# Maximum pass over 65 rows, scores over 66, and expert tiles summed in the output instead of in a buffer of their own

## The chip, the cores and the metric

The kernel is one program on one core of a Trainium2 chip. The metric is the device time of one launch in microseconds (us). Engines are named as in the profile: PE is TensorE's matmul, PEld its weight load, DVE is VectorE, ACT is ScalarE, POOL is GpSimd, SP is SyncE, which here only issues DMAs. A q behind a name is that engine's DMA-issuing side.

## The reference

```python
x = x + tanh(g_xattn[0]) * xattn0(layernorm(x), ctx)          # 16 heads of 16, softmax over 256 keys
x = x + tanh(g_ffn[0])   * ffn0(layernorm(x))                  # 256 -> 1024 -> 256, ternary weights, relu
x = x + tanh(g_xattn[1]) * xattn1(layernorm(x), ctx, ctx, mask)  # as above with biases and a mask
# mixture of experts, top 2 of 8, on layernorm(x)
logits = einsum('bsd,ed->bse', z, w_router)
top_logits, idx = top_k(logits, 2)
h = gelu(einsum('eud,bsd->bseu', w_up, z) + b_up)              # 1024 hidden
y = einsum('edu,bseu->bsed', w_down, h) + b_down
x = x + tanh(g_ffn[1]) * sum_k(softmax(top_logits)[k] * y[idx[k]])
```

x is 16 batches of 256 tokens of 256 floats, so 4096 tokens, and every token goes to two experts.

## The kernel before, in words

Precise products are made of fp16 pairs (a high and a low part). For attention, each head's 16 query and key rows are stored four times below one another with high and low parts paired off, the "stack": 64 rows of the contraction for one head, `q_st` and `k_st`, written by eight DMAs a batch (`stack`, L1006 to L1014) from `qk_dram`.

**Main part** (from the start to about 1290 us). A head passes through `maximum` (L409: two matmuls over the 64 stack rows, L419, whose row maxima DVE takes at L671 or L676), later, when eight heads' maxima are there, through `shift` (the negated maxima are transposed on PE, L467, copied by DVE, L689, and put by a 4 KB DMA on SP's queue, L995, into row 64 of `q_st`; row 64 of `k_st` is all -1), then through `sum` (L423: two matmuls over 65 rows, L437, in layer 1 with the mask added by L436, ACT takes the exponential at L587), and for two heads at a time through `weigh` (L446, L458). A written plan of halves of 16 head slots says which batch's maxima, whose sums and which dense stages (projections, feed-forward, norms, `SLOTS`) stand in which slot; each engine walks the same plan in its own order. For each slot PE's order is `maximum` of a head, `sum` of a head, at every second slot a `weigh`, and then dense work. Eight steps of the plan (two batches each trip) run in a loop, the others are unrolled. SP's queue carries, in plan order, the store of q and k (L1003), the eight stack loads (L1014), the pieces of the expert weights (L1030, L1037), the shift row (L995) and the inputs.

A **prologue** block loads weights, fills constants and splits weights into pairs. There ACT's queue writes -1 to row 64 of layer 0's two `k_st` buffers with four DMAs (L1139), and behind them in ACT's own order stands the weight splitting (L1143), which DVE's splitting (L1178) waits for.

**Expert tiles.** In the main part each token's normalised row with its weight and its number are scattered by POOL (L978) into `sorted_dram`, sorted by expert. 39 tiles of 256 rows follow, in a software pipeline (`tile_loop`, L1334): at step t, PE transposes tile t+1 (L1380), multiplies tile t up (L1395, 48 matmuls) and tile t-1 down (L1409, 48 matmuls); ACT loads (L1424), casts (L1435) and takes the gelu (L1448, 16 for a tile); DVE makes low parts (L1475, L1481), adds the bias to the result (L1493), multiplies it by the token's weight (L1499) and makes its address (L1498); POOL scatters the two halves of the tile (L1462) into `y_dram`, which has two rows for every token, one for each of its experts. The weights of experts 0 and 1 are there at the start; one more is loaded (L985, two DMAs of 1 MB) with every tile.

**Final part** (from 1728 us): after the last scatter landed, `y_dram`'s two planes and `x3_dram` (the sum up to layer 1's attention) are loaded in eight pieces (L1521, L1523; the first pieces of x3 come early), added (L1538) and stored to the output (L1529).

Of the kernel before, what the change touches and what calls it, by code (L numbers as in the profile page):

```python
# [108 lines left out]
SPARE = 2  # L109
PAIR = 2  # L110
# [82 lines left out]
def build(nc, a, out):  # L193
# [5 lines left out]
    x3_dram = dram("x3_dram", [NTOK, D], F32)  # L199
    sorted_dram = dram("sorted_dram", [(NE + 1) * REGION, ROW], F32)  # L200
    y_dram = dram("y_dram", [2 * NTOK, D], F32)
# [194 lines left out]
    class Tensor(Idle):  # L396
# [12 lines left out]
        def maximum(self, u, head):  # L409

            pe, l, b = self.pe, u.layer, u.batch
            if head == 0:
                pe.wait_ge(s(f"stack_in{l}{b.par}"), b.pair(128, 128))
            if due(u.count(NH, head - 1)):
                pe.wait_ge(s("smax_done"), u.count(NH, head - 1))
            bank = s_ps[head % 2]
            q, k = q_st[l][b.par], k_st[l][b.par]
            for tt in range(TT):
                last = nc.tensor.matmul(bank[:, tt * T:(tt + 1) * T], q[0:64, head, tt * P:(tt + 1) * P],  # L419
                                        k[0:64, head, :], start=True, stop=True)  # L420
            last.then_inc(s("scores_ready"), 1)

        def sum(self, u, head):  # L423
# [4 lines left out]
            if head == 0 and l and b.trip is None and b.first < 2:  # L428
                pe.wait_ge(s(f"minus1_in{b.par}"), 32)
# [233 lines left out]
    class Vector(Idle):  # L663
# [65 lines left out]
        def dense(self, kind, what, b, use):  # L729
# [134 lines left out]
            elif what == "weights":  # L864
# [9 lines left out]
                for k in range(2):  # L874
                    rk = rows[b.par][k]
                    nc.vector.tensor_copy(rk[:, :, D:D + 1], weights[:, :, k:k + 1])
                    last = nc.vector.tensor_scalar(rk[:, :, D + 1:D + 2], target.unsqueeze(2), float(k * NTOK), None,
                                                   ALU.add)
# [109 lines left out]
    class Sync(Idle):  # L988
# [3 lines left out]
        def shift(self, u, g, use):  # L992
            self.sp.wait_ge(s(f"spare_read{use.bank}"), use.count())
            apart(self.sp, use.count())
            self.sp.dma_start(q_st[u.layer][u.batch.par][64:65, 8 * g:8 * g + 8, :], shift[g]  # L995
# [43 lines left out]
        def dense(self, kind, what, b, use):  # L1039
# [11 lines left out]
            elif what == "stack1":  # L1051
                self.stack(1, b)
                if b.trip is None and b.first < 2:

                    for g in range(2):
                        sp.dma_start(k_st[1][b.par][64:65, 8 * g:8 * g + 8, :], minus).then_inc(s(f"minus1_in{b.par}"), 16)
# [22 lines left out]
            elif kind == "post" and what == "out":  # L1079
                sp.wait_ge(s("var_postz"), b.lin(1, 1))  # L1080
                apart(sp, b.lin(1, 1))
                sp.dma_start(x3_dram.rearrange("(b c p) d -> b p c d", p=P, c=TT)[b.index], x3
# [12 lines left out]
    minus = keep("minus", [NH // 2, T], F16)  # L1095
    part = keep("part", [P, 2], F32)
# [6 lines left out]
    with nc.Block() as block:  # L1103
        @block.sync
        def _(sp):
# [16 lines left out]
            sp.wait_ge(s("minus_in"), 16 * 4)  # L1122

        @block.scalar
        def _(act):
# [22 lines left out]
        def _(pool):  # L1148
            nc.gpsimd.memset(minus, -1.0).then_inc(s("minus_made"), 1)
# [144 lines left out]
    y = [sb([P, TT, D], F32) for p in range(2)]  # L1294
    meta = [sb([P, TT, 2], F32) for p in range(2)]
    aim = [[keep(f"aim{p}{t}", [P, 1], I32) for t in range(TT)] for p in range(2)]


    CH = 4
    CHUNKS = NTOK // P // CH  # L1300
    EARLY = (ARENA - sb.at) // (CH * D)
    late_part = Carver(ARENA - EARLY * CH * D)
    x3_early = [late_part([P, CH * D], F32) for n in range(EARLY)]

    def chunked(ap):
        rows_of = ap.rearrange("(p r) d -> p (r d)", p=P)
        return lambda n: rows_of[:, n * CH * D:(n + 1) * CH * D]

    x3_src = chunked(x3_dram)
# [24 lines left out]
    def tile_loop(eng, step):  # L1334

        def at(n, trip=None):
            step(*[Tile(n + k, trip) if 0 <= n + k < TILES else None for k in (0, 1, -1)])
# [7 lines left out]
        for n in range(2 + 2 * trips, TILES + 1):  # L1345
# [6 lines left out]
    with nc.Block() as block:  # L1352
        @block.sync
        def _(sp):
# [7 lines left out]
            for e in range(FIRST_EXPERTS, NE):  # L1362
                sp.wait_ge(s("rows_turned"), e + 1)
# [53 lines left out]
        def _(act):  # L1417
# [9 lines left out]
            def step(t, after, prev):  # L1427
# [26 lines left out]
        def _(pool):  # L1454
            def step(t, after, prev):
# [120 lines left out]
```

## Time and profile before

| what | value |
|---|---|
| median of the runs shown | 1778.65 us (1777.86 to 1786.3, 3 runs) |
| profiled execution, its own time | 1783.26 us |
| its span, first to last instruction | 1781.5 us |
| mean granted TensorE clock | 0.921 of full speed |
| PE busy | 1531.8 us, 86% of the span |
| PE weight loads | 999.3 us, 56% |
| DVE, ACT, POOL busy | 1068.1, 806.5, 380.2 us |
| HBM traffic | 98 GB/s over the span |

The span is what the rows cover; 1.8 us lie around it. PE's weight loads overlap its matmuls. The busy share is a mean over three parts with different limits, so the rows below are of one stretch each.

### The profile page before, as it was taken

What the parts mean: (1) busy time and instruction counts of PE and PEld (TensorE: products, weight loads), DVE (VectorE), ACT (ScalarE), POOL (GpSimd) and SP (SyncE); (2) the same over time, 40 slices, a digit from 0 to 9 for tenths busy, and PEclk for the clock granted to TensorE, in tenths of its full rate; (3) what the DMA queues carried; (4) which work ended last, traced back from release to release, by engine and by line L of the source; (5) the groups of instructions that cost most, each with busy time, mean ns of one, the idle gap of its engine ahead of it and who ended that gap; (6) DMA issues with size and microseconds to landing.
All of it is one profiled execution on the core that took longest, in us unless ns stands there. A gap on an engine that the chain in (4) does not pass through costs nothing. (4 is left out here: it accounts for less than half of the span.)

```text
span 1781.5 us, 38459 instructions
## 1 busy us (share of the span) xinstructions
PE 1531.8 (86%) x12174; PEld 999.3 (56%) x12175; DVE 1068.1 (60%) x3305; ACT 806.5 (45%) x1761; POOL 380.2 (21%) x391
## 2 busy tenths in 40 slices
PE   1496799999799899989999999795489999999970
PEld 0243455555455455545555555362279999999970
DVE  2454567777577577767777777464434444444434
ACT  1043344554445445535455455251246666665540
POOL 2002212232223132322232222131201111111120
PEclk8578899999899999989999999795789999999995
DMA  7303765465544744627447444313657111111108
GB/s 191 52 25 69 134 113 90 103 118 93 115 90 90 132 73 102 118 73 132 90 101 132 78 101 85 72 43 66 229 193 259 53 46 48 47 48 42 47 11 318
DMA packets 171930, 179.07 MB, mean 101 GB/s; under 512 B 13133, under 2 KB 146831, under 8 KB 169616
## 3 DMA queue, kind: packets, MB, share of 16 engines
q1 hardware_dynamic: 149552, 140.71, 37.9%
q10 hardware_dynamic: 15424, 19.52, 3.7%
q0 software_dynamic: 6816, 17.06, 2.6%
q8 instruction: 80, 1.31, 0.3%
q14 instruction: 58, 0.48, 0.1%
HBM read 109.16 MB, written 65.41 MB: 98 GB/s over the span
## 5 line engine op out<-in xcount | busy, mean ns | idle before, releaser
L587 ACT ACTIVATE arena<-psum 128x512 f32<-128x512 f32 x512 | 307.4, 603 | 427.4 <-PE psum L437 425.1
L419 PE MATMUL psum<-arena 64*128 64x256 f16 x1024 | 209.7, 289 | 120.5 <-DMA arena<-qk_dram 62.4
L458 PE MATMUL psum<-arena 128*32 128x256 f32 x2048 | 282.3, 397 | 0.0
L676 DVE CUSTOM_DVE_ANT_0 psum<-psum,arena 128x256 f32<-128x256 f32 x512 | 206.3, 445 | 84.2 <-PE psum L419 79.6
L1448 ACT ACTIVATE arena<-psum,bu 128x256 f32<-128x256 f32 x624 | 232.1, 522 | 16.6 <-PE psum L1395 11.9
L437 PE MATMUL psum<-arena 65*128 65x256 f16 x1024 | 234.7, 283 | 0.0
L671 DVE TENSOR_REDUCE arena<-psum 128x2 f32<-128x512 f32 x256 | 173.0, 685 | 74.9 <-PE psum L419 73.3
L1395 PE MATMUL psum<-arena 128*128 128x256 f16 x1872 | 211.9, 273 | 0.1
L1409 PE MATMUL psum<-arena 128*128 x1872 | 210.6, 273 | 0.0
L910 POOL TENSOR_TENSOR arena<-arena,half_f 128x2 f32<-128x2 f32 x64 | 45.1, 704 | 713.2 <-DVE arena L712 713.1
L1395 PEld LDWEIGHTS psum<-arena 128*128 x1872 | 183.7, 98 | 21.8 <-issue 0.5
L1409 PEld LDWEIGHTS psum<-arena 128*128 128x128 f16 x1872 | 183.1, 98 | 21.3
L419 PEld LDWEIGHTS psum<-arena 64*128 64x128 f16 x1024 | 58.6, 96 | 237.6 <-issue 108.2
L1481 DVE TENSOR_TENSOR arena<-arena 128x512 f16<-128x512 f32 x156 | 108.0, 692 | 137.2 <-ACT arena L1448 137.2
L458 PEld LDWEIGHTS psum<-arena 128*32 128x32 f32 x2048 | 99.1, 112 | 112.0 <-issue 58.9
L1462 POOL DMA_INDIRECT y_dram<-arena,aim x78 | 75.9, 974 | 369.0 <-DVE arena L1499 357.1
L436 PE MATMUL psum<-arena,ident_b 128*128 128x256 bf16 x512 | 131.8, 282 | 1.5 <-DMA arena<-arena 1.4
L696 DVE TENSOR_TENSOR arena<-psum,arena 128x512 f16<-128x512 f32 x112 | 77.1, 689 | 88.1 <-ACT arena L655 87.1
L655 ACT ACTIVATE arena<-psum 128x512 f16<-128x512 f32 x112 | 66.7, 596 | 126.0 <-PE psum L475 73.3
L978 POOL DMA_INDIRECT sorted_dram<-rows,row_i x64 | 69.4, 1084 | 237.1 <-DVE row_i L898 149.5
L437 PEld LDWEIGHTS psum<-arena 65*128 65x128 f16 x1024 | 81.6, 99 | 61.4 <-issue 49.7
L485 PE MATMUL psum<-arena 128*128 128x256 f16 x768 | 103.6, 287 | 1.2 <-DVE arena L696 1.2
(148 smaller groups left out, 1922.1 us busy)
## 6 DMA issues: line engine op xcount, KB each, us to landing
arena<-qk_dram SPq DMA_DIRECT2D x256, 128.0 KB, 6.4
qk_dram<-arena SPq DMA_DIRECT2D x32, 512.0 KB, 3.2
split_dram<-arena SPq DMA_DIRECT2D x32, 512.0 KB
arena<-split_dram SPq DMA_DIRECT2D x16, 1024.0 KB, 6.9
arena<-sorted_dram ACTq DMA_DIRECT2D x39, 264.0 KB, 3.0
arena<-in_x SPq DMA_DIRECT2D x32, 256.0 KB, 3.1
arena<-in_w_up SPq DMA_DIRECT2D x16, 512.0 KB, 9.7
arena<-in_w_down SPq DMA_DIRECT2D x16, 512.0 KB, 9.5
```

Of the source, the lines that this page charges most:

```text
L419: last = nc.tensor.matmul(bank[:, tt * T:(tt + 1) * T], q[0:64, head, tt * P:(tt + 1) * P], k[0:64, head, :], start=True, stop=True)
L436: nc.tensor.matmul(bank[:, kt * T:(kt + 1) * T], ident_b, mask[:, 1, kt, :], start=True, stop=False)
L437: last = nc.tensor.matmul(bank[:, kt * T:(kt + 1) * T], k[0:65, head, kt * P:(kt + 1) * P], q[0:65, head, :], start=not l, stop=True)
L458: ins = nc.tensor.matmul(dst, va[:, kt, head, :], probs[head % 4][:, kt, :], start=kt == 0, stop=kt == TT - 1)
L485: last = nc.tensor.matmul(bank[:, m * T:(m + 1) * T], w[:, i, dt, m * P:(m + 1) * P], act[:, j, dt, :], start=n == 0, stop=n == len(terms) ...
L587: nc.scalar.activation(rr(probs[head % 4], "p a b -> p (a b)"), st_ps[head % 2], ACT.Exp, scale=DH ** -0.5).then_inc(s("probs_ready"), 1)
L671: last = nc.vector.reduce_max(smax[0][:, :, head:head + 1], bank, X)
L676: last = nc.vector.tensor_tensor_reduce(bank[:, tt, :], bank[:, tt, :], mask[:, 0, tt, :], 1.0, 3.0 * MASKED, ALU.add, ALU.max, smax[1][:, ...
L1395: last = nc.tensor.matmul(up_bank(c)[:, m * TILE:(m + 1) * TILE], rr(w_exp, "p e w i f -> p e (w i f)")[:, e, (i * DT + dt) * FF + ft * P: ...
L1409: last = nc.tensor.matmul(y_bank(p)[:, tt * D:(tt + 1) * D], g[p][:, i, ft, tt * P:(tt + 1) * P], rr(w_exp, "p e w i f -> p e (w i f)")[:, ...
L1448: last = nc.scalar.activation(to, up_bank(c)[:, m * TILE:(m + 1) * TILE], ACT.Gelu, bias=rr(bu, "p e f -> p (e f)")[:, bass.ds(e * FT + ft ...
L1481: nc.vector.tensor_tensor(g[t.par][:, 1, 2 * c:2 * c + 2, :], g_f[c % 2], g[t.par][:, 0, 2 * c:2 * c + 2, :], ALU.subtract).then_inc(s("g_ ...
```

## The change

Row numbers and places in the attention:

```diff
+ZERO_ROW, SHIFT_ROW = 64, 65
         def maximum(self, u, head):
             if head == 0:
                 pe.wait_ge(s(f"stack_in{l}{b.par}"), b.pair(128, 128))
+                if l and b.trip is None and b.first < 2:
+                    pe.wait_ge(s(f"minus1_in{b.par}"), 16 * 6)
...
-                last = nc.tensor.matmul(bank[:, tt * T:(tt + 1) * T], q[0:64, head, tt * P:(tt + 1) * P],
-                                        k[0:64, head, :], start=True, stop=True)
+                last = nc.tensor.matmul(bank[:, tt * T:(tt + 1) * T], q[0:SHIFT_ROW, head, tt * P:(tt + 1) * P],
+                                        k[0:SHIFT_ROW, head, :], start=True, stop=True)
         def sum(self, u, head):
-            if head == 0 and l and b.trip is None and b.first < 2:
-                pe.wait_ge(s(f"minus1_in{b.par}"), 32)
...
-                last = nc.tensor.matmul(bank[:, kt * T:(kt + 1) * T], k[0:65, head, kt * P:(kt + 1) * P],
-                                        q[0:65, head, :], start=not l, stop=True)
+                last = nc.tensor.matmul(bank[:, kt * T:(kt + 1) * T], k[0:SHIFT_ROW + 1, head, kt * P:(kt + 1) * P],
+                                        q[0:SHIFT_ROW + 1, head, :], start=not l, stop=True)
```

Row 64 of both stacks is now zero, so it adds nothing, and the shift row is row 65. The zeros are written once: for layer 0 in the prologue (below), for layer 1 with the first two batches' stacks on SP's queue, six 4 KB DMAs each instead of two.

```diff
             for p in range(2):
                 for g in range(2):
-                    act.dma_start(k_st[0][p][64:65, 8 * g:8 * g + 8, :], minus).then_inc(s("minus_in"), 16)
+                    some = slice(8 * g, 8 * g + 8)
+                    for dst, src in ((k_st[0][p][SHIFT_ROW:SHIFT_ROW + 1, some, :], minus),
+                                     (k_st[0][p][ZERO_ROW:ZERO_ROW + 1, some, :], nothing),
+                                     (q_st[0][p][ZERO_ROW:ZERO_ROW + 1, some, :], nothing)):
+                        act.dma_start(dst, src).then_inc(s("minus_in"), 16)
```

On ACT's queue in the prologue this is the piece of its order between the last small load and the weight splitting. Before:

```order
L1134 DMA bu<-in_b_up 128x64
L1139 DMA arena<-minus 1x8x256 x4
L1143 ACT_TABLE_LOAD
L1143 ACTIVATE arena<-arena 128x512 x6
```

And now:

```order
L1138 DMA bu<-in_b_up 128x64
L1147 DMA arena<-minus 1x8x256
L1147 DMA arena<-nothing 1x8x256 x2
L1147 DMA arena<-minus 1x8x256
L1147 DMA arena<-nothing 1x8x256 x2
L1147 DMA arena<-minus 1x8x256
L1147 DMA arena<-nothing 1x8x256 x2
L1147 DMA arena<-minus 1x8x256
L1147 DMA arena<-nothing 1x8x256 x2
L1151 ACT_TABLE_LOAD
```

Twelve DMAs stand ahead of the table load and the splitting where four stood.

In the expert part, x3 is stored to the output itself (no `x3_dram`), and each tile's result is added to the rows of the output in place. The step has one more argument, `before`, the tile two back. POOL's program:

```diff
-            def step(t, after, prev):
+            for p in range(2):
+                nc.gpsimd.memset(so_far[p], 0.0).then_inc(s("so_far_clear"), 1)
+            def step(t, after, prev, before):
+                if before:
+                    p = before.par
+                    for tt in range(TT):
+                        pool.wait_ge(s("y_ready"), before.lin(TT, tt + 1))
+                        nc.gpsimd.indirect_dma_start(
+                            out_rows, bass.IndirectOffsetOnAxis(ap=aim[p][tt], axis=0), y[p][:, tt, :], None,
+                            bounds_check=NTOK - 1, oob_is_err=False).then_inc(s(f"y_out{p}"), 16)
+                    pool.wait_ge(s(f"y_out{p}"), before.pair(32, 32))
                 if prev:
                     p = prev.par
-                    pool.wait_ge(s("y_ready"), prev.lin(1, 1))
+                    pool.wait_ge(s("aim_ready"), prev.lin(1, 1))
                     for tt in range(TT):
                         nc.gpsimd.indirect_dma_start(
-                            y_dram, bass.IndirectOffsetOnAxis(ap=aim[p][tt], axis=0), y[p][:, tt, :], None,
-                            bounds_check=2 * NTOK - 1, oob_is_err=False).then_inc(s(f"y_out{p}"), 16)
+                            so_far[p][:, tt, :], None, out_rows, bass.IndirectOffsetOnAxis(ap=aim[p][tt], axis=0),
+                            bounds_check=NTOK - 1, oob_is_err=False).then_inc(s(f"so_far_in{p}{tt}"), 16)
```

POOL's order of the last tiles, before (the loop's second scatter, its branch, and the four tiles behind the loop):

```order
L1462 DMA y_dram<-arena,aim 8192x256 x2
L1342 REGISTER_ALU
L1342 COMPARE_AND_BRANCH
L1462 DMA y_dram<-arena,aim 8192x256 x8
L1352 UNCONDITIONAL_BRANCH
```

And now:

```order
L1341 COMPARE_AND_BRANCH
L1462 DMA out<-arena,aim 4096x256 x2
L1475 DMA arena<-out,aim 128x256 x2
L1462 DMA out<-arena,aim 4096x256 x2
L1475 DMA arena<-out,aim 128x256 x2
L1462 DMA out<-arena,aim 4096x256 x2
L1475 DMA arena<-out,aim 128x256 x2
L1462 DMA out<-arena,aim 4096x256 x2
L1475 DMA arena<-out,aim 128x256 x2
L1462 DMA out<-arena,aim 4096x256 x2
```

For every tile two scatters (L1462) and two gathers (L1475) alternate; the gathers of a tile stand behind the landing of the scatters of the tile before it.

DVE's program of a step, `low(t, c)` being what the loop over c (L1481) did:

```diff
+                if prev:
+                    dve.wait_ge(s("meta_ready"), prev.lin(1, 1))
+                    nc.vector.tensor_copy(share_of[p], meta[p][:, :, 0:1]).then_inc(s("share_kept"), 1)
+                    for tt in range(TT):
+                        last = nc.vector.tensor_copy(aim[p][tt], meta[p][:, tt, 1:2])
+                    last.then_inc(s("aim_ready"), 1)
                 if t:
+                    low(t, 0)
+                    low(t, 1)
+                if before:
+                    for tt in range(TT):
+                        dve.wait_ge(s(f"so_far_in{p}{tt}"), before.pair(16, 16))
+                        nc.vector.scalar_tensor_tensor(y[p][:, tt, :], y[p][:, tt, :], share_of[p][:, tt, :],
+                                                       so_far[p][:, tt, :], ALU.mult, ALU.add
+                                                       ).then_inc(s("y_ready"), 1)
+                if t:
+                    low(t, 2)
+                    low(t, 3)
...
-                    for tt in range(TT):
-                        nc.vector.tensor_copy(aim[p][tt], meta[p][:, tt, 1:2])
-                        last = nc.vector.tensor_scalar(y[p][:, tt, :], y[p][:, tt, :], meta[p][:, tt, 0:1], None,
-                                                       ALU.mult)
-                    last.then_inc(s("y_ready"), 1)
```

DVE's order of one step behind the loop, before:

```order
L1475 TENSOR_TENSOR arena<-psum,arena 128x512
L1481 TENSOR_TENSOR arena<-arena 128x512 x4
L1350 TENSOR_LOAD expert_i
L1350 ISA x2
L1493 ISA
L1493 TENSOR_TENSOR arena<-psum,arena 128x256 x2
L1498 CAST aim<-arena 128x1
L1499 TENSOR_SCALAR arena<-arena 128x256
L1498 CAST aim<-arena 128x1
L1499 TENSOR_SCALAR arena<-arena 128x256
L1505 COPY arena<-arena 128x4
```

And now:

```order
L1492 TENSOR_TENSOR arena<-psum,arena 128x512
L1501 COPY arena<-arena 128x2
L1503 CAST aim<-arena 128x1 x2
L1484 TENSOR_TENSOR arena<-arena 128x512 x2
L1515 SCALAR_TENSOR_TENSOR arena<-arena 128x256 x2
L1484 TENSOR_TENSOR arena<-arena 128x512 x2
L1349 TENSOR_LOAD expert_i
L1349 ISA x2
L1528 ISA
L1528 TENSOR_TENSOR arena<-psum,arena 128x256 x2
L1534 COPY arena<-arena 128x4
```

The casts moved ahead of the low parts, the two multiplies are gone, and two operations that multiply and add (L1515, for the tile two back) stand between the second and the third low part (L1484).

The rest: the loop runs one step longer, the expert loads wait for every second tile, and the final block is removed.

```diff
-                sp.wait_ge(s("rows_turned"), e + 1)
+                sp.wait_ge(s("rows_turned"), 2 * (e - FIRST_EXPERTS) + 1)
...
-            for n in range(EARLY):
-                sp.dma_start(x3_early[n], x3_src(n)).then_inc(s("x3_in"), 16)
...
-            for n in range(CHUNKS):
-                for k in range(2):
-                    sp.dma_start(slots[k][n], y_src[k](n)).then_inc(s(f"terms_in{n}"), 16)
...
-                act.dma_start(dst(n), slots[0][n]).then_inc(s("out_done"), 16)
```

## Rows read from the trace of the kernel before

**Rows 1.** Windows: PE, PEld, DVE, ACT, POOL busy (instructions), clock, DMA share, GB/s.

```profile
636.20:671.50 35.30, 34.25 (x271) 18.53 (x271) 27.59 (x88) 17.00 (x32) 9.31 (x10) 1.00 0.54 105
671.50:703.40 31.90, 31.43 (x249) 18.54 (x249) 23.27 (x86) 17.12 (x37) 8.92 (x8) 1.00 0.59 109
1300.00:1728.00 428.00, 427.50 (x3897) 383.67 (x3896) 198.10 (x462) 256.65 (x664) 73.99 (x76) 1.00 0.25 81
1728.00:1781.50 53.50, 0.03 (x1) 0.00 (x0) 21.09 (x22) 0.00 (x0) 1.95 (x2) 0.53 0.68 265
```

**Rows 2.** Timeline of PE: start, us, operations [idle before, releaser].

```profile
850.87 0.39 PE L419 MATMUL psum<-arena 64*128 64x256 f16 x2
851.19 0.39 PE L437 MATMUL psum<-arena 65*128 65x256 f16 x2
851.42 1.48 PE L495 MATMUL psum<-arena 128*128 128x256 f16 x12
852.83 0.39 PE L419 MATMUL psum<-arena 64*128 64x256 f16 x2
```

**Rows 3.** Windows of line L419 alone: PE, PEld busy (instructions), clock, DMA share, GB/s.

```profile
636.20:671.50 35.30, 7.31 (x38) 2.02 (x38) 1.00 0.54 105
671.50:703.40 31.90, 5.19 (x28) 1.54 (x28) 1.00 0.59 109
```

**Rows 4.** Timeline of the stretch from 636.2 to 671.5: PE and SP's queue.

```profile
646.18 0.39 PE L419 MATMUL psum<-arena 64*128 64x256 f16 x2 [0.83 <-DVE arena L676]
661.64 0.71 SPq L995 DMA_DIRECT2D arena<-arena  x1
671.49 0.28 PE L436 MATMUL psum<-arena,ident_b 128*128 128x256 bf16 x1
```

**Rows 5.** PE's waits from 22 to 1290: us in total, times, longest.

```profile
PE psum L419 <- DMA arena<-qk_dram: 62.4, 5, 16.6
PE psum L436 <- DMA arena<-arena: 1.4, 4, 0.6
```

**Rows 6.** Windows around two waits of PE, columns as in group 1.

```profile
215.90:217.50 1.60, 0.05 (x2) 0.01 (x1) 1.60 (x6) 0.82 (x2) 1.52 (x2) 1.00 0.00 0
218.80:229.00 10.20, 10.20 (x45) 4.28 (x42) 4.53 (x20) 3.45 (x8) 0.00 (x0) 0.50 0.01 1
647.00:657.00 10.00, 9.89 (x89) 5.46 (x86) 7.80 (x32) 5.34 (x10) 4.42 (x5) 1.00 0.27 86
```

**Rows 7.** Timeline of the prologue.

```profile
9.06 3.37 ACTq L1139 DMA_DIRECT2D arena<-minus  x4
14.41 3.70 DVE L1178 TENSOR_TENSOR arena<-arena 128x512 f16<-128x512 f32 x6 [14.26 <-ACT arena L1143]
26.05 0.69 PE L475 MATMUL psum<-ident,arena 128*128 128x128 f32 x2 [26.05 <-DVE arena L719]
```

**Rows 8.** Timeline of one expert tile, all engines.

```profile
1377.36 0.34 DVE L1499 TENSOR_SCALAR arena<-arena 128x256 f32<-128x256 f32 x1
1378.56 0.97 POOL L1462 DMA_INDIRECT y_dram<-arena,aim  x1 [8.70 <-DVE arena L1499]
1379.40 5.40 PE L1409 MATMUL psum<-arena 128*128 x48
1379.84 0.97 POOL L1462 DMA_INDIRECT y_dram<-arena,aim  x1 [0.30 <-issue]
1383.06 0.69 DVE L1481 TENSOR_TENSOR arena<-arena 128x512 f16<-128x512 f32 x1 [0.77 <-ACT arena L1448]
1385.98 0.69 DVE L1481 TENSOR_TENSOR arena<-arena 128x512 f16<-128x512 f32 x1 [0.77 <-ACT arena L1448]
```

**Rows 9.** DMA issues, median us to landing: from 1322 to 1326, then over all.

```profile
y_dram<-arena,aim POOLq DMA_INDIRECT x2, 4.5
...
y_dram<-arena,aim POOLq DMA_INDIRECT x78, 3.3
```

**Rows 10.** Source line L978: duration ns min/median/max, first and last start.

```profile
L978 POOL DMA_INDIRECT sorted_dram<-rows,row_i x64: 967/977/1887, 336.9 to 1286.9; - x64
```

More of the change, by code:

```diff
@@ L876, in dense @@
                     nc.vector.tensor_copy(rk[:, :, D:D + 1], weights[:, :, k:k + 1])
-                    last = nc.vector.tensor_scalar(rk[:, :, D + 1:D + 2], target.unsqueeze(2), float(k * NTOK), None,
-                                                   ALU.add)
+                    last = nc.vector.tensor_copy(rk[:, :, D + 1:D + 2], target.unsqueeze(2))
                 links.link(last)
@@ L994, in shift @@
             apart(self.sp, use.count())
-            self.sp.dma_start(q_st[u.layer][u.batch.par][64:65, 8 * g:8 * g + 8, :], shift[g]
+            self.sp.dma_start(q_st[u.layer][u.batch.par][SHIFT_ROW:SHIFT_ROW + 1, 8 * g:8 * g + 8, :], shift[g]
                               ).then_inc(s(f"shift_in{g}"), 16)
@@ L1055, in dense @@
                     for g in range(2):
-                        sp.dma_start(k_st[1][b.par][64:65, 8 * g:8 * g + 8, :], minus).then_inc(s(f"minus1_in{b.par}"), 16)
+                        some = slice(8 * g, 8 * g + 8)
+                        for dst, src in ((k_st[1][b.par][SHIFT_ROW:SHIFT_ROW + 1, some, :], minus),
+                                         (k_st[1][b.par][ZERO_ROW:ZERO_ROW + 1, some, :], nothing),
+                                         (q_st[1][b.par][ZERO_ROW:ZERO_ROW + 1, some, :], nothing)):
+                            sp.dma_start(dst, src).then_inc(s(f"minus1_in{b.par}"), 16)
             elif kind == "mid" and what == "out":
@@ L1095, in build @@
     minus = keep("minus", [NH // 2, T], F16)
+    nothing = keep("nothing", [NH // 2, T], F16)
     part = keep("part", [P, 2], F32)
@@ L1148, in _ @@
         def _(pool):
+            nc.gpsimd.memset(nothing, 0.0)
             nc.gpsimd.memset(minus, -1.0).then_inc(s("minus_made"), 1)
@@ L1294, in build @@
     y = [sb([P, TT, D], F32) for p in range(2)]
+    so_far = [sb([P, TT, D], F32) for p in range(2)]
+    share_of = [sb([P, TT, 1], F32) for p in range(2)]
     meta = [sb([P, TT, 2], F32) for p in range(2)]
     aim = [[keep(f"aim{p}{t}", [P, 1], I32) for t in range(TT)] for p in range(2)]
[L1299 to L1309, printed above, removed]
     def up_bank(c):
@@ L1336, in at @@
         def at(n, trip=None):
-            step(*[Tile(n + k, trip) if 0 <= n + k < TILES else None for k in (0, 1, -1)])
+            step(*[Tile(n + k, trip) if 0 <= n + k < TILES else None for k in (0, 1, -1, -2)])
         at(-1)
@@ L1344, in tile_loop @@
             at(3, trip)
-        for n in range(2 + 2 * trips, TILES + 1):
+        for n in range(2 + 2 * trips, TILES + 2):
             at(n)
@@ L1425, in load, with step @@
                               ).then_inc(s(f"got_in{p}"), 16)
-            def step(t, after, prev):
+            def step(t, after, prev, before):
                 if after:
@@ L1477, in step @@
                                             ).then_inc(s("rT_ready"), 1)
[L1478 to L1483 removed]
+                if prev:
+                    p = prev.par
+                    if due(prev.pair(32, 0)):
+                        dve.wait_ge(s(f"y_out{p}"), prev.pair(32, 0))
+                    dve.wait_ge(s("meta_ready"), prev.lin(1, 1))
[3 more added lines that the diff above has]
+                    last.then_inc(s("aim_ready"), 1)
+                if t:
+                    low(t, 0)
+                    low(t, 1)
+                if before:
+                    p = before.par
+                    dve.wait_ge(s("y_read"), before.lin(1, 1))
+                    dve.wait_ge(s("share_kept"), before.lin(1, 1))
+                    for tt in range(TT):
[6 more added lines that the diff above has]
+                    low(t, 3)
                 if prev:
```

57 lines of the change are left out of this document (16 added, 41 removed).

## The prediction

> **What bounds the kernel now.** I read the windows of one trip of the main loop, of the expert tiles and of the end first, because the page's shares mix them. The 53.5 us after 1728 have no PE work at all: they are transfers and additions [rows 1]. The expert tiles are PE-bound: 427.50 us busy of 428.00, for 39 tiles, so 11.0 us a tile [rows 1]. A step of the main loop (two halves of the plan, some 67 us) falls into two kinds of stretch. In one PE is busy 31.43 of 31.90 us; in the other 34.25 of 35.30 [rows 1]. The second looks PE-bound too, but the timeline says otherwise: PE waits 0.83 us for DVE's maxima at 646.18, and it ends when L436 starts at 671.49, behind a shift row that SP issued only at 661.64, since eight stack loads and pieces of expert weights stand ahead of it [rows 4]. There a faster PE arrives early at the same two events. The list of PE's waits agrees: that shift row is waited for four times, 1.4 us in all [rows 5], so in the other steps it comes just before its use.
>
> **The switch of the array's shape.** Two L437 (65 rows) are followed by a full-array matmul 0.23 us after the first's start; two L419 (64 rows) of the same columns by the next 0.32 us after: 0.09 us more to leave the 64 rows [rows 2]. Entering costs as much: from the start of twelve L495 to L419 are 1.41 us, twelve at the tiles' mean (427.50 us for 3897, 0.110) are 1.32 [rows 1, 2]. The 65-row pair is followed by full matmuls with no such gap, so row 64 is what is bought. TensorEngine Tiling (Array Packing), Key Properties, in the Trainium skill says that a change of tiling mode, not of the tile, drains TensorE; the gap is what that would look like.
>
> **The change, term by term**, against the profiled execution's own time, 1783.26 us (span 1781.5 and 1.8 around it), which is 4.6 above the median of the runs shown.
>
> *Main part.* In the written order 489 of the 512 heads' L419 are followed by a full-array matmul, and 447 follow one (the rest follow L458, behind which I see no price). 936 switches by 0.09 are 84 us of PE time. How much of it returns depends on the stretch.
> - Twelve PE-bound stretches, each with 28 L419, so 14 heads [rows 3]: 28 × 0.09 = 2.5 us each, all returned: 30.
> - Thirteen stretches of the other kind, each with 38 L419, 19 heads, with 32 switches [rows 3]: 2.9 us each, 37 in all. Only what the shift row leaves comes back. Bounds are 0 and 2.9 a stretch; as the row is late in four and barely early in others [rows 5], I take 0.5: 6.5.
> - The rest, 17 us, lies before 211 us and behind 1081 us, where PE waits five times, 62.4 us, for stack loads [rows 5]; I take a quarter, 4.
> - The clock. A wait of 1.6 us at 215.9, DVE being busy throughout, was followed by 10.2 us at a granted clock of 0.50, the lower of the two levels; behind the wait of 0.83 us the clock stayed at 1.00 [rows 6]. PE now saves some 0.8 us between 636 and 646, where DVE sets the pace, so this wait grows to about 1.6 us. I let one stretch in four of the thirteen fall to the lower level. 10.2 us at half speed lose 5.1 us of PE work, of which the stretch's spare time (2.9 saved, 0.5 returned) hides about 2.4: 3.3 × 2.7 = 9 lost.
> Together 30 + 6.5 + 4 − 9 = 32 us gained. The bounds are 5 (only a part of the PE-bound stretches, clock lost in most steps) and 84.
>
> *Prologue and first stacks.* Eight more 4 KB DMAs stand on ACT's queue ahead of the table load and the weight splitting. Four took 3.37 us, 0.84 each; DVE's splitting waits for ACT's, and PE's first matmul for DVE [rows 7]. So 8 × 0.84 = 6.7 us later, nothing hides it; at the shift row's 0.71 [rows 4] it were 5.7. On SP's queue behind layer 1's first two stacks four more each, 2.8 us a batch, which PE now awaits at the first `maximum`; that is in the unrolled start, where other transfers are waited for anyway: +1 (0 to 3). Sum +7.7 (5.7 to 10).
>
> *Expert tiles: PE's work is the same.* DVE loses two multiplies of 0.34 us ahead of the row metadata that the next load waits for, and gains two multiply-adds between the second and the third low part, where it idles 0.77 us before each [rows 8]; by the length of the multiply they take 0.4 to 0.5 each. The last low part ends at 1386.67, PE needs it at 1379.40 + 11.0 = 1390.4, so 3.7 us are spare [rows 8]. What can set the pace is the new chain from tile to tile: multiply-add (0.48), DVE to POOL (0.86, from 1377.70 to 1378.56), the second scatter 1.28 behind the first, landing of a scatter, a step to the first gather (0.2), landing of a gather. I put the gather at the scatter's landing, since both are 128 rows of 1 KB. At the median 3.3 us [rows 8, 9]: 0.48 + 0.86 + 1.28 + 3.3 + 0.2 + 3.3 = 9.4, below 11.0, so 0. At the 4.5 us seen beside the expert loads [rows 9] it is 11.8; those loads now come in every second tile and so for twelve tiles, but with the 3.7 us spare I take 0 here too (bound +4). The later expert loads themselves are far ahead of their tiles.
>
> *End.* The last multiplication down ends at 1728.0, then came 53.5 us [rows 1]. Now tile 37's sum is made at about 1727 (4.4 us into the last down, as 1383.06 + 0.69 lies behind 1379.40 [rows 8]). Then scatter 37 (0.5 + 0.9 + 1.3 + 3.3) to 1733, gather 38 (0.2 + 1.3 + 3.3) to 1737.6, sum 0.5, POOL 0.9, the second scatter with 3.3 landing: 1742. So 14 us stand where 53.5 stood: −39.5 (−36 to −43).
>
> Sum: −32 + 7.7 + 0 − 39.5 = −63.8. 1783.3 − 63.8 = 1719.5, and 4.6 lower against the median: **1715 us**.
>
> **The rivals.**
> *A, the whole switch price returns.* If the shift row comes earlier because the SP queue's stages follow PE, the thirteen stretches shrink as well and the clock holds: 84 instead of 32 gives 1663. For it: the queue's start hangs on a store of q and k that PE makes. Against it: the waits for DVE at 646.18 and for the shift row [rows 4].
> *B, the main part gives nearly nothing.* The wait for DVE grows in every step and the clock falls to half behind most of them [rows 6]; 5 us instead of 32: 1742. Against it: the wait at 646.18 itself was harmless, and the saving just doubles it.
> *C, gathers longer than a tile.* L978, an issue like these, usually takes 0.98 us but up to 1.887 where DVE is busy beside it [rows 10]. With three of the chain's issues 0.9 longer it is 12.1 us, 1.1 × 38 = +42: 1757. SBUF — State Buffer in the Trainium skill, under 'The "DVE blocks DMA" trap', says that descriptors of a DMA issued by POOL are held while DVE holds the shared port in a two-port mode; DVE's operations on fp32 in SBUF would be such here. L1462, beside the same low parts, never took long: 0.97 us [rows 8], so by the trace the sum stays.
> *D, slower.* One mechanism, the chain scatter, landing, gather, landing of each tile. If both landings are the loaded 4.5 us and the issues long in every tile, it is 11.8 + 2.7 = 14.5 us, 3.5 × 38 = +133: 1848. It turns the whole change into a loss from 11.0 + 63.8 / 38 = 12.7 us a tile. Against it: the load that gave 4.5 us is over after some thirteen tiles.
>
> **How the numbers follow.** Forecast 0.62, A 0.10, B 0.13, C 0.10, D 0.05. The range goes from 1680, between the forecast and A (main part 67 us), to 1750, which takes in B with 8 us for its bounds; A, D and most of C stay out, 2 in 10. No change that can be told is within 0.5%, 8.9 us. Faster by more has all but D and a corner of C: 0.93; same 0.02; slower 0.05.
>
> **What the changed profile would show.** Leaving and entering `maximum` as short as `sum`: L421 to L437's successor 0.23 us. The stretches as from 671.5 shorter by 2.5 us, those as from 636.2 by 0.5, with longer waits of PE for DVE and for the shift row. Clock: low slices that weren't there. First matmul at 32.8 instead of 26.05. Tiles still 11.0 us with PE busy throughout, DVE waiting for the gather less than a tenth of a microsecond or not at all. The end 14 us behind the last down. I am wrong if the shift row moves with PE (then faster), if waits of 1.6 us bring the lower clock in most steps, or if tiles are over 11.0 us, PE waiting for the third low part.

## The result and the profile after

The changed kernel takes 1703.92 us (median of 4, 1698.84 to 1706.44), the kernel before 1779.68 us beside it (median of 4): ratio 0.9564, 95% interval 0.9529 to 0.9600. The profiled execution took 1701.76 us over a span of 1699.8 us. The forecast was 1715 with a range of 1680 to 1750: the range held it, and the gain is 76 us where 64 were summed up. Several terms of the sum were off, in both directions.

Both kernels issue the same 12174 matmuls in the same order, so the n-th of one can be set against the n-th of the other. That gives the ledger (us from the span's start):

| place | before | after | shift |
|---|---|---|---|
| first matmul | 26.05 | 30.31 | +4.3 |
| start of the first stretch of the loop's kind | 211.62 | 212.38 | +0.8 |
| end of the thirteenth | 1081.02 | 1040.14 | −40.9 |
| last maximum | 1244.70 | 1196.23 | −48.5 |
| first multiplication up | 1301.76 | 1253.36 | −48.4 |
| third tile's | 1310.37 | 1267.40 | −43.0 |
| last multiplication down | 1727.76 | 1684.74 | −43.0 |
| end of the span | 1781.5 | 1699.8 | −81.7 |

Of the −41.6 in the loop's part, −30.7 lie in the twelve PE-bound stretches and −10.9 in the thirteen that end behind the shift row. Nine of the twelve are shorter by 2.3 to 2.6 us each; the other three contain an edge of the loop, where PE stands still for 6 to 10 us and its clock falls behind it, and gave 9.3 together (6.5 in the run with the rows alone), so their part is the less certain.

The same views as before, first PE's timeline, whose rows answer to [rows 2]:

```profile
832.00 0.38 PE L421 MATMUL psum<-arena 65*128 65x256 f16 x2
832.22 0.38 PE L437 MATMUL psum<-arena 66*128 66x256 f16 x2
832.44 1.47 PE L495 MATMUL psum<-arena 128*128 128x256 f16 x12
833.75 0.38 PE L421 MATMUL psum<-arena 65*128 65x256 f16 x2
```

From a maximum to the next sum 0.22 us instead of 0.32, from twelve L495 to the next maximum 1.31 instead of 1.41: both gaps of 0.09 to 0.10 are gone. The windows answer to [rows 1] (PE, PEld, DVE, ACT, POOL busy, clock, DMA share, GB/s):

```profile
614.00:649.00 35.00, 31.44 (x272) 20.77 (x270) 28.33 (x90) 17.04 (x32) 9.30 (x10) 1.00 0.54 106
649.00:678.50 29.50, 28.64 (x248) 20.49 (x249) 22.04 (x84) 16.79 (x36) 8.90 (x8) 1.00 0.63 118
...
755.00:1038.00 283.00, 266.87 (x2299) 182.29 (x2296) 225.36 (x765) 149.18 (x298) 79.47 (x79) 1.00 0.58 110
...
1267.40:1685.00 417.60, 417.60 (x3826) 375.65 (x3823) 198.48 (x491) 247.18 (x644) 162.47 (x151) 1.00 0.28 88
1685.00:1699.80 14.80, 0.01 (x1) 0.00 (x0) 1.73 (x4) 0.00 (x0) 5.33 (x5) 0.67 0.01 1
```

The PE-bound stretch went from 31.9 to 29.5 us. In the other, PE's work fell from 34.25 to 31.44, but the stretch only from 35.3 to 35.0. The long window shows the granted clock at its upper level over eight such stretches. The timeline of the stretch from 614 (PE, SP's queue), as [rows 4]:

```profile
623.92 0.39 PE L421 MATMUL psum<-arena 65*128 65x256 f16 x2 [1.17 <-DVE arena L676]
633.70 3.76 SPq L1013 DMA_DIRECT2D arena<-qk_dram  x8
639.34 0.71 SPq L994 DMA_DIRECT2D arena<-arena  x1
648.98 0.28 PE L436 MATMUL psum<-arena,ident_b 128*128 128x256 bf16 x1 [1.55 <-DMA arena<-arena]
```

And PE's waits from 22 to 1290 us, as [rows 5]:

```profile
PE psum L421 <- DMA arena<-qk_dram: 62.3, 5, 16.6
...
PE psum L421 <- DVE arena L676: 21.7, 23, 1.8
...
PE psum L436 <- DMA arena<-arena: 15.7, 11, 2.6
```

The wait for the shift row grew from 1.4 us in 4 times to 15.7 in 11: that is where the larger part of the missing saving of these stretches went. The waits for DVE's maxima grew beside it, those behind L676 from this row of the kernel before to 21.7:

```profile
PE psum L419 <- DVE arena L676: 15.4, 20, 1.6
```

PE, which waits for the row of 4 KB, goes on 9.6 us after its issue at 639.34.

The prologue answers to [rows 7]:

```profile
8.19 1.26 ACTq L1147 DMA_DIRECT2D arena<-minus  x1
...
15.41 1.28 ACTq L1147 DMA_DIRECT2D arena<-nothing  x2
...
16.72 1.28 ACT L1151 ACT_TABLE_LOAD   x1 [16.56 <-issue]
```

Twelve DMAs take 8.5 us, 0.64 each but for the first. The start of the tiles has a wait that no step of the prediction had:

```profile
1252.19 13.38 SPq L984 DMA_DIRECT2D arena<-split_dram  x4
...
1253.88 0.38 ACTq L1421 DMA_DIRECT2D arena<-sorted_dram  x1
...
1263.62 1.11 PE L1377 MATMUL psum<-ident,arena 128*128 128x128 f32 x4 [3.31 <-DMA arena<-sorted_dram]
```

Two expert loads of 1 MB are issued 1.7 us ahead of the third row tile's load, on which PE then starts 9.7 us after its issue; behind PE's wait of 3.31 us the granted clock is 0.50 for 3.4 us. Before, the first expert load stood a tile later, at 1308.82, behind that row tile's load. A steady tile, whose rows answer to [rows 8], shows the chain from sum to sum:

```profile
1654.02 0.88 DVE L1515 SCALAR_TENSOR_TENSOR arena<-arena 128x256 f32<-128x256 f32 x2
...
1655.34 1.12 POOL L1462 DMA_INDIRECT out<-arena,aim  x1 [3.33 <-DVE arena L1515]
...
1656.77 1.12 POOL L1462 DMA_INDIRECT out<-arena,aim  x1 [0.31 <-issue]
...
1659.96 1.04 POOL L1475 DMA_INDIRECT arena<-out,aim  x1 [2.07 <-DMA out<-arena,aim]
...
1661.30 1.01 POOL L1475 DMA_INDIRECT arena<-out,aim  x1 [0.30 <-issue]
...
1663.92 0.87 DVE L1515 SCALAR_TENSOR_TENSOR arena<-arena 128x256 f32<-128x256 f32 x2
```

DVE reaches the next sum without a wait, and PE starts a tile every 10.9 us. Behind the last tile, where nothing else paces it, the chain runs free and shows its own length:

```profile
1682.45 0.48 DVE L1515 SCALAR_TENSOR_TENSOR arena<-arena 128x256 f32<-128x256 f32 x1 [1.57 <-DMA arena<-out,aim]
...
1690.30 0.48 DVE L1515 SCALAR_TENSOR_TENSOR arena<-arena 128x256 f32<-128x256 f32 x1 [4.37 <-DMA arena<-out,aim]
...
1693.19 1.00 POOL L1462 DMA_INDIRECT out<-arena,aim  x1 [0.30 <-issue]
```

7.9 us from sum to sum, 3 below a tile.

### The profile page after: what moved, and what is told of

It reads as the page before. It is cut to its first block and busy times, and to the rows that moved or that the text cites. A ratio compares the mean times of both kernels' runs of the same rounds, so it can differ in the third digit from the quotient of the medians.

```text
span 1699.8 us, 38868 instructions
## 1 busy us (share of the span) xinstructions
PE 1449.9 (85%) x12174; PEld 1065.6 (63%) x12175; DVE 1049.0 (62%) x3328; ACT 802.0 (47%) x1761; POOL 472.0 (28%) x472
## 5 line engine op out<-in xcount | busy, mean ns | idle before, releaser
L421 PE MATMUL psum<-arena 65*128 65x256 f16 x1024 | 209.0, 289 | 126.5 <-DMA arena<-qk_dram 62.3
L676 DVE CUSTOM_DVE_ANT_0 psum<-psum,arena 128x256 f32<-128x256 f32 x512 | 206.0, 445 | 74.0 <-PE psum L421 42.3
L437 PE MATMUL psum<-arena 66*128 66x256 f16 x1024 | 232.4, 281 | 0.2 <-DMA arena<-arena 0.2
L1392 PE MATMUL psum<-arena 128*128 128x256 f16 x1872 | 213.4, 275 | 0.2 <-DVE arena L1492 0.2
L421 PEld LDWEIGHTS psum<-arena 65*128 65x128 f16 x1024 | 93.0, 102 | 176.6 <-DMA arena<-qk_dram 64.3
L1392 PEld LDWEIGHTS psum<-arena 128*128 x1872 | 184.4, 99 | 22.8 <-issue 0.9
L1484 DVE TENSOR_TENSOR arena<-arena 128x512 f16<-128x512 f32 x156 | 107.2, 692 | 95.0 <-ACT arena L1445 95.0
L436 PE MATMUL psum<-arena,ident_b 128*128 128x256 bf16 x512 | 129.1, 277 | 15.7 <-DMA arena<-arena 15.7
L1462 POOL DMA_INDIRECT out<-arena,aim x78 | 85.1, 1091 | 148.9 <-DVE arena L1515 136.9
L1475 POOL DMA_INDIRECT arena<-out,aim x78 | 82.7, 1060 | 129.7 <-issue 89.9
L437 PEld LDWEIGHTS psum<-arena 66*128 66x128 f16 x1024 | 102.4, 100 | 18.8 <-issue 1.6
```

What stands on the lines that cost most here:

```text
L421: last = nc.tensor.matmul(bank[:, tt * T:(tt + 1) * T], q[0:SHIFT_ROW, head, tt * P:(tt + 1) * P], k[0:SHIFT_ROW, head, :], start=True, st ...
L437: last = nc.tensor.matmul(bank[:, kt * T:(kt + 1) * T], k[0:SHIFT_ROW + 1, head, kt * P:(kt + 1) * P], q[0:SHIFT_ROW + 1, head, :], start= ...
L676: last = nc.vector.tensor_tensor_reduce(bank[:, tt, :], bank[:, tt, :], mask[:, 0, tt, :], 1.0, 3.0 * MASKED, ALU.add, ALU.max, smax[1][:, ...
L1392: last = nc.tensor.matmul(up_bank(c)[:, m * TILE:(m + 1) * TILE], rr(w_exp, "p e w i f -> p e (w i f)")[:, e, (i * DT + dt) * FF + ft * P: ...
L1462: nc.gpsimd.indirect_dma_start(out_rows, bass.IndirectOffsetOnAxis(ap=aim[p][tt], axis=0), y[p][:, tt, :], None, bounds_check=NTOK - 1, oo ...
L1484: nc.vector.tensor_tensor(g[t.par][:, 1, 2 * c:2 * c + 2, :], g_f[c % 2], g[t.par][:, 0, 2 * c:2 * c + 2, :], ALU.subtract).then_inc(s("g_ ...
```

## The experiments

Kernels of one group ran on one chip with runs of the kernel before. "Ledger" is the shift of a place against the kernel before, as above.

**Rows alone.** The kernel before with the first two diffs of the change only.

> The kernel before with only the row change (maximum over 65 rows, scores over 66, the zero rows written in the prologue and with the first two stacks); experts, y_dram and the final sum stay as before. Theory: the gap at a change of the array's shape is the gain of the main part, so the tiles start 48 us earlier than before (prologue +4, main part -52), the tiles and the 53.5 us behind them stay: 1779.7 - 48 = 1732 us. Rival: part of the main part's gain comes with the other edits (x3 stored to the output, other times on the queues); then this kernel gains clearly less than 48, say 20 to 35 us.

Measured: 1737.97 us, before 1781.67, ratio 0.9763 (0.9736 to 0.9790). Ledger: first matmul +4.4, first multiplication up −49.2, last down −48.8. So the row change makes the whole gain of the main part, and the 5.4 us at the start of the tiles belong to the other edits. The median says −44, the profiled execution −49: the executions differ by some microseconds, and this kernel shows one reason, here in a window and a row of PE's timeline:

```profile
848.69 0.28 PE L437 MATMUL psum<-arena,ident_b 128*128 128x256 bf16 x1 [2.07 <-DMA arena<-arena]
```

```profile
849.00:856.00 7.00, 7.00 (x49) 4.79 (x48) 4.20 (x11) 1.79 (x3) 1.22 (x2) 0.76 0.18 46
```

A wait of 2.07 us for the shift row is followed by 7 us at a mean granted clock of 0.76, so half of it at the lower level.

**The maximum over 64 rows again.**

```diff
-q[0:SHIFT_ROW, head, tt * P:(tt + 1) * P], k[0:SHIFT_ROW, head, :]
+q[0:ZERO_ROW, head, tt * P:(tt + 1) * P], k[0:ZERO_ROW, head, :]
```

> The changed kernel with one edit: the maximum's two matmuls read 64 rows again, the stacks keep 66 rows. Theory of the shape gap: each change between 64 rows and the full array costs 0.09 us again, so 0.32 us from the maximum's start to the sum's start instead of 0.22, and the main part is as long as before: 1704 + 52 = 1756 us. Rival: the clock or the queues gave the gain, then this kernel stays within 15 us of 1704.

Measured: 1751.91, ratio to before 0.9829 (0.9799 to 0.9859); 48 us more than the changed kernel. PE's timeline:

```profile
893.08 1.47 PE L495 MATMUL psum<-arena 128*128 128x256 f16 x12
894.49 0.39 PE L421 MATMUL psum<-arena 64*128 64x256 f16 x2
894.81 0.28 PE L436 MATMUL psum<-arena,ident_b 128*128 128x256 bf16 x1
```

1.41 and 0.32 us are back with nothing but one row less. The thirteen and the twelve stretches sum to within 0.2 and 4.9 us of the kernel before, the 4.9 at the loop's edges. This and the run before settle the gap at the change between 64 and more rows as the cause of the main part's gain. What TensorE does in these 0.09 us no run here shows.

**The expert loads as before.**

```diff
-sp.wait_ge(s("rows_turned"), 2 * (e - FIRST_EXPERTS) + 1)
+sp.wait_ge(s("rows_turned"), e + 1)
```

> The changed kernel with the expert loads at the tiles of before (expert e waits for row tile e+1, so the first load stands after three tiles instead of after one, and one follows in every tile instead of every second). Theory: the 3.3 us in which PE waits for the third row tile at 1263 and the lower clock behind it go, because no 1 MB load stands beside that row tile's load: 1704 - 5.4 = 1699 us, tiles 10.92 us apart all through, as the gather chain has 3 us to spare also beside the loads. Rival 1: what costs the 5 us is the clearing of so_far or the new order on DVE, then no change. Rival 2: gathers beside a load in every tile take longer than a tile, then 3 to 15 us slower.

Measured: 1703.4, no difference to the changed kernel; but two differences cancel. Ledger: third tile −47.7 (4.7 better), last down −44.5. In the tiles 3.2 us were lost, 2.71 of them here (DVE and PE):

```profile
1310.83 0.48 DVE L1515 SCALAR_TENSOR_TENSOR arena<-arena 128x256 f32<-128x256 f32 x1 [4.38 <-DMA arena<-out,aim]
1311.23 1.29 DVE L1484 TENSOR_TENSOR arena<-arena 128x512 f16<-128x512 f32 x2
...
1312.68 5.71 PE L1406 MATMUL psum<-arena 128*128 x48 [2.71 <-DVE arena L1484]
```

The second gather, issued at 1304.48 just ahead of a pair of expert loads, landed so late that DVE waited 4.38 us, the third and fourth low parts came late, and PE waited for them. That is the mechanism of rivals C and D, with landings instead of long issues. So the first part of the theory held and rival 2 too, at its lower end.

**Expert loads two tiles later, every second tile.**

```diff
-sp.wait_ge(s("rows_turned"), 2 * (e - FIRST_EXPERTS) + 1)
+sp.wait_ge(s("rows_turned"), 2 * (e - FIRST_EXPERTS) + 3)
```

> The changed kernel with every expert load two tiles later (expert e after row tile 2(e-2)+3 instead of 2(e-2)+1), so still one load in two tiles. Theory: both faults of the two schedules go. No load beside the third row tile (5 us at the start of the tiles), and no load in every tile, beside which the chain of scatter and gather outran a tile once in the run with the loads of before (PE waited 2.7 us): tiles start 48 us earlier than in the kernel before and end 48 us earlier, 5 us less than the changed kernel: 1699. Rival: the row tile that a load then falls on is hit the same way, and it stays at 1704.

Measured: 1694.93 (1693.15 to 1706.37), ratio 0.9529 (0.9487 to 0.9571). Ledger: third tile −49.1, last down −48.3, so 5.3 us better there than the changed kernel, as expected, 1.0 of it from before the tiles. The medians differ by more, but the intervals of the two ratios overlap, so it is the ledger that carries this. It does so over more runs than one: from the first multiplication up to the last down the six kernels with the changed load schedule lose 5.4 to 7.3 us against the kernel before, this one 1.1 and the last one below, with the same schedule, 1.4.

**The shift row on another queue.** The same DMA at the same place of the plan, issued by POOL:

```diff
+    class Pool(Idle):
+        def shift(self, u, g, use):
+            self.pool.wait_ge(s(f"spare_read{use.bank}"), use.count())
+            self.pool.dma_start(q_st[u.layer][u.batch.par][SHIFT_ROW:SHIFT_ROW + 1, 8 * g:8 * g + 8, :], shift[g]
+                                ).then_inc(s(f"shift_in{g}"), 16)
```

> The changed kernel with the shift row's DMA issued by POOL instead of SP, at the same place in the plan. Theory: in the stretches that end behind the shift row it is late because it stands behind eight stack loads and an expert piece on SP's queue; on another queue it lands some 3 us after its issue, PE's 15.7 us of waits for it go, and DVE's pace is what is left: 10 to 25 us faster than the changed kernel, 1680 to 1694. Rival: the transfers share the 16 DMA engines whatever the queue, so the row lands as late as before, or POOL's issue comes later than SP's because POOL waits elsewhere: no change or a few us slower.

Measured: 1677.87, ratio 0.9429 (0.9401 to 0.9457), 26 us under the changed kernel. The window of the stretch and rows of its timeline (PE, POOL):

```profile
596.90:629.70 32.80, 30.92 (x272) 20.99 (x271) 26.71 (x88) 16.42 (x32) 10.45 (x12) 1.00 0.55 101
```

```profile
606.83 0.39 PE L421 MATMUL psum<-arena 65*128 65x256 f16 x2 [1.17 <-DVE arena L676]
...
619.71 0.54 POOL L909 DMA_DIRECT2D arena<-arena  x1 [5.91 <-DVE arena L689]
```

Of 15.7 us of waits for the row 0.4 are left. Eleven of the thirteen stretches now last 32.7 to 32.8 us, and the thirteen together are 38.1 us shorter than before, where the changed kernel has 10.9. The wait for DVE is as long as in the changed kernel, 1.17 us, and the larger part of the 1.9 us that PE is idle.

But the expectation that the row lands some 3 us after its issue failed, and its rival was half right. DVE's copy of the row, in the changed kernel, and the row's own line in the DMA view of this one from 619 to 621:

```profile
636.35 0.41 DVE L689 CAST arena<-psum 8x256 f16<-8x256 f32 x1
```

```profile
arena<-arena POOLq DMA_DIRECT2D x1, 4.0 KB, 8.2
```

Beside the stack loads the row still takes 8.2 us to land, 7.0 to 8.5 in the thirteen stretches, where its median over all 64 is 1.8. What changed is the issue. In the changed kernel the copy is made 22.8 us into the stretch (at 636.76, the stretch starts at 614.0), but SP is busy with the stack loads and two weight pieces and issues the row only at 25.3. POOL issues it at 22.8 (619.71 from 596.9), right behind the copy, and it lands 1.7 us before its use. So SP's order of issue held the row back by some 2.5 us, and the slow transfer beside the loads remained. One cost comes with the change: POOL starts the tiles' part later (first row of this kernel, then of the changed one, in two fences).

```profile
1220.41 0.99 POOL L1459 MEMSET arena<- 128x512 f32 x2 [12.49 <-POOLq L1274]
```

```profile
1246.75 0.99 POOL L1453 MEMSET arena<- 128x512 f32 x2 [7.27 <-POOLq L1268]
```

The tiles' first multiplication gives back 5 us of the ledger. That this is POOL's queue being drained fits, but wasn't tried.

**The same on ACT's queue.**

> The changed kernel with the shift row's DMA issued by ACT. Theory: any queue without the stack loads ahead of it lets the shift row land in 2 to 3 us, so the stretches behind it shrink to 32.7 us as they did with POOL's queue; ACT loses 64 issues and some waiting for DVE but is busy under half the time: 1678 to 1685. Rival: what helped was POOL's queue being another kind of queue, or ACT's wait for DVE's copy holds up the exponentials, which PE waits for: 1695 to 1720.

Measured: 1685.18, ratio 0.9459 (0.9441 to 0.9476): at the far edge of the theory's span. The thirteen stretches are 28.5 us shorter, and there is no 5 us at the tiles' start (−64.2, then −64.8). ACT issues the row 22.4 to 23.1 us into the twelve stretches behind the first, about as early as POOL does, and PE's waits for it are down to 0.3 us: it is the earlier issue that helps, not one kind of queue. The stretches last 33.3 to 33.5 us here against 32.7 to 32.8. ACT now waits 31.8 us in all for DVE's copy before it goes on to an exponential, which would explain that, but it wasn't tried:

```profile
ACT arena L593 <- DVE arena L695: 31.8, 12, 2.8
```

**The queue alone, on the kernel before.**

> The kernel before with one edit, the shift row's DMA issued by POOL. Theory: with 64-row maxima PE itself needs 34.3 of the 35.3 us of a stretch that ends behind the shift row, so only the rest can go: 13 stretches by at most 1 us, and the small waits of the early steps, 1780 - 10 = 1770 us or later; the two gains need each other (48 with rows alone, under 10 with the queue alone, 74 together in the main part). Rival: the shift row is a cost of its own, worth 26 us here too: 1754.

Measured: 1775.97, before 1780.13, ratio 0.9977 (0.9966 to 0.9988). By the medians that is 4 us. In the profiled execution, the fastest of its ten, the thirteen stretches are 11.2 us shorter, the last maximum −16.2, and 5 of it is lost at the tiles' start. The rival of 26 us falls. 65 rows alone give 11 us in these stretches, the queue alone 11, both 38. But 5 to 6 us of either 11 lie in the first stretch, where the kernel before runs 10.2 us at the lower clock [rows 6] and these two executions stay at the upper level. In the other twelve stretches 65 rows alone give 5, the queue alone 5, both 30: there the two gains need each other even more.

**The zero rows without DMAs.** First, six memsets on DVE for rows 64 and 65 in place of all twelve DMAs:

```diff
+            for p in range(2):
+                nc.vector.memset(k_st[0][p][ZERO_ROW:SHIFT_ROW + 1], -1.0).then_inc(s("row_set"), 1)
+                nc.vector.memset(q_st[0][p][ZERO_ROW:ZERO_ROW + 1], 0.0)
+            dve.wait_ge(s("row_set"), 2)
+            for p in range(2):
+                nc.vector.memset(k_st[0][p][ZERO_ROW:ZERO_ROW + 1], 0.0)
```

> The changed kernel with layer 0's rows 64 and 65 filled by six memsets on DVE, which is idle until 18 us, instead of twelve DMAs on ACT's queue (8.5 us from 8.19 to 16.7). Theory: those DMAs stand ahead of the weight splitting and nothing covers them, so PE's first matmul comes 8 us earlier than in the changed kernel (at 22 instead of 30.3), if the weights have landed by then: 1704 - 8 = 1696. Rival: the splitting waits for the weights' own loads, which end not much before 12 us, or the saving is taken up again by the first stack loads, which PE waits for: 0 to 4 us.

Measured: 1705.67, ratio 0.9565 (0.9540 to 0.9591), no gain; first matmul at 29.7 instead of 30.3. The theory fell to its rival and to a second cause:

```profile
12.55 1.67 ACT L1143 ACTIVATE arena<-arena 128x512 f16<-128x512 f32 x3 [2.41 <-DMA arena<-in_wv]
...
16.28 1.76 DVE L1181 MEMSET arena<- 1x2048 uint32 x1 [0.37 <-issue]
...
18.06 3.70 DVE L1185 TENSOR_TENSOR arena<-arena 128x512 f16<-128x512 f32 x6
```

The splitting could start at 12.55, when the weights were there, but DVE was busy with memsets until 18.04. A zero row, filled as 2048 words of 32 bits, costs 1.76 us; the two rows of -1, filled as 4096 fp16 numbers in each partition, cost 3.47. Then only the four zero rows by memset, the -1 rows by four DMAs as before:

> The changed kernel with layer 0's four zero rows filled by four memsets on DVE (1.76 us each in the run with six memsets, so over by some 10 us, before ACT's splitting begins), and only the four DMAs of -1 left on ACT's queue, as before the change. Theory: the eight extra DMAs cost the 4.3 us by which PE's first matmul is later, so it is back at 26.1: 1704 - 4 = 1700. Rival: the first stack loads, for which PE waits 16.6 us, take the gain up again, then the first maximum at 48.4 is not earlier than 51.

Measured: 1696.0, ratio 0.9537 (0.9514 to 0.9561). First matmul at 26.8, first maximum at 49.5 instead of 52.2. The eight DMAs' cost is shown, at 3.5 us in the profiled executions. These two differ by 9.7 us in all, the medians by 8, and 7.3 are there by the third batch's first maxima (149.91 before: the changed kernel at +2.9, this one at −4.4). Up to that place executions of the same program part differ by as much: the kernel with the rows alone, with all twelve DMAs, stands at −3.3. So no more than the 3.5 us can be put down to the DMAs.

**All three mends.**

> The changed kernel with the three mends together: the shift row's DMA on POOL's queue, every expert load two tiles later, the zero rows by four memsets on DVE. Theory: the gains lie in different parts and add up: 26 + 5 + 4 less than 1704, so 1669 us. Rival: the earlier start is lost in the early steps, where PE waits for the stack loads, and the tiles start when POOL's queue is drained: 1675 to 1678, no better than the shift row alone.

Measured: 1669.52 (1666.97 to 1672.58, 5 runs), before 1779.51, ratio 0.9380 (0.9362 to 0.9397). This is the fastest version, 34 us under the changed kernel, and the sum of the parts. Ledger: last maximum −78.8, first up −73.7, last down −72.3.

## Why the prediction was right, and where it was not

- **The shape gap**: right in size. 0.09 was read from two intervals of the kernel before; removed, it gave 2.3 to 2.6 us in each of nine PE-bound stretches (2.5 forecast) and −30.7 us in all twelve (30 forecast), and put back alone it cost 48. Rival B, a main part that gives nearly nothing, failed with it: −52.7 without the prologue's part.
- **The thirteen stretches behind the shift row**: −10.9 where 6.5 were taken; the bound of 37 was what is there, 38.1 once the row is on another queue. The step named two things that set the pace, DVE and the shift row. The row's half held. DVE's half failed: its wait grew to 1.17 us (1.6 was said), but PE caught up, and with the row out of the way the stretch is 2.5 us shorter. Rival A failed in the point given for it: the queue's start did not follow PE's saving within the stretch at all, as SP issued the row 25.4 us into the stretch before and 25.3 now.
- **The clock**: 9 us were set aside for lower stretches after longer waits for DVE. None came after 1.17 us. The changed kernel's thirteen stretches stayed at the upper level but for 3.4 us at 218.9, behind a wait of 1.79 us for DVE in the first of them; at that place the kernel before had 10.2 [rows 6]. In the kernel with the rows alone the lower clock followed a wait of 2.07 us for the shift row, but not one of 2.13 us for DVE that ended at 212.74. So the length of one wait doesn't foretell it by itself, as the term assumed, and this mis-sized term is the largest error of the sum.
- **The rest of the main part**: −11.1 (−3.5 before 212 us, −7.6 behind 1040) where 4 gained and 1 lost were summed up. A quarter of the price of 17 us was a guess. How much of the 11 is the price is not shown: the stretch before 212 us differs by several us between executions, and behind the loop the kernel also spent 3.4 us less at the lower clock.
- **The prologue**: +4.3 where 6.7 were computed. The term took 0.84 us a DMA, the mean of a row of four; eight more cost 0.64 each, 5.1 in all, and the queue came to them 0.9 us sooner. The lower row in hand, 0.71, was nearer.
- **The start of the tiles**: missed, +5.4. "The later expert loads themselves are far ahead of their tiles" looked at when a load is needed, not at what it stands beside. The first wait was the same formula at its smallest value, 1 instead of 3, so the first load came earlier, not later.
- **The tiles**: right in the time, no change from the third to the last, PE busy 417.60 of 417.60 us. The chain was 7.9 us where 9.4 were estimated. The sign named for it missed: DVE did wait for gathers, 12 times and 15.0 us in all, 2.8 the longest, nearly all of it before 1380 while experts load; the spare time of PE hid it. Rivals C and D didn't come, but the run with a load in every tile shows that they were near while experts load: one gather 4.38 us late was enough. The evidence against C was misread: of the 78 scatters L1462 before, only 4 had a low part (L1481) beside them at all. Here low parts do run beside them, and the mean of L1462 is 1.09 us where it was 0.97, far from the 0.9 more of rival C. The SBUF — State Buffer page of the Trainium skill, 'The "DVE blocks DMA" trap', has POOL kept from writing descriptors while DVE runs an operation in a two-port mode, as an fp32 copy within SBUF does. The prediction took all of DVE's fp32 work in SBUF for such, though the low parts and L1515 are no copies but have two inputs each. What is behind the 0.12 us no run here shows.
- **The end**: right, 14.8 us where 14 were forecast in place of 53.5 (the gather of tile 38 adds up to 1737.8, not 1737.6, which moves nothing).

The errors: 9 + 8 + 4.4 + 2.4 more gained, 5.4 + 0.8 less, 18 us net on the profiled executions (−81.7 against −63.8), 11 on the medians. That the range held the result is owed to its width as well: two of its terms, the clock and the start of the tiles, had the wrong sign or were missing.

## What to carry to other kernels

Where matmuls over 64 rows alternate with ones over 65 or all 128, look at start-to-start intervals: if an extra 0.09 us stands at each change, as here, a zero row that makes them 65 buys it back. When a stretch ends behind a small transfer, compare the time at which its data is ready with the time of its issue, and ask what its queue issues in between, before asking which engine is the bound; here one line on another queue, issued 2.5 us earlier, more than tripled what the row change gave in those stretches. When a schedule of loads is thinned, write out its first entries: the first load may have moved the other way.

## What the hardware did that was not expected

- A 4 KB copy beside eight stack loads of 128 KB takes 7.0 to 8.5 us to land even when another engine's queue issues it; its median over all 64 issues is 1.8 us. Behind the loads on SP's queue 9.6 us went by from issue to use.
- A memset of one partition takes DVE 1.76 us for 2048 words of 32 bits, and one of two partitions 3.47 us for 4096 fp16 elements each: one of 128 partitions with 528 fp32 elements (L744) takes 0.50 us in the changed kernel, so the time went with the elements of a partition and not with the partitions or bytes.
- A scatter on POOL, landing and the gather behind it close a loop through DRAM in 7.9 us for 128 rows of 1 KB each way, two of each.
